# One plain float32 matmul per block for the output half of the experts, in place of three on high and low parts

### What is the reference?

```python
x = x + ga * _L0_attn_ref(h, ...)
...
out = silu(xf @ Ws1 + bs1) @ Ws2 + bs2                 # layer 0, shared expert
for e in range(E):                                      # E = 8, two of them weighted per token
    h = silu(xf @ We1[e] + be1[e]) @ We2[e] + be2[e]
    out = out + sum(tg * (ti == e), -1)[:, None] * h
...
fc1 = gelu(einsum('ech,ehf->ecf', xt, moe_w1))          # layer 1, eight experts
fc2 = einsum('ecf,efh->ech', fc1, moe_w2)
```

### What was edited?

The output half of a block becomes one plain float32 matmul of the weights as loaded (tile wraw) and the activation as ScalarE wrote it (tile AF, a ring of six buffers). The high and low parts of the activation and of the second weights are gone, with the instructions that made them on ScalarE, VectorE and GpSimd. Since the output matmul now reads the loaded weights themselves, the load of an expert's weights waits for the last output matmul of the expert two before it, which used the same buffer. The scheduler's table has new durations (output 0.88 in place of 0.65, the weight tasks halved), so the order on the engines is another one too.

```diff
-        W1h, W1l, W2h, W2l = ([sb(f"{n}_{s}", [P, NJ0, P], F32R) for s in range(2)] for n in ("w1h", "w1l", "w2h", "w2l"))
-
-        AH = sb("AH", [P, RING, CH], F32R)
-        AL = sb("AL", [P, RING, CH], F32R)
+        W1h, W1l = ([sb(f"{n}_{s}", [P, NJ0, P], F32R) for s in range(2)] for n in ("w1h", "w1l"))
+
+        AF = sb("AF", [P, RING, CH])
...
-                          "activate:0.57 high:0.54 w_high:1.1"),
+                          "activate:0.57 w_high:0.55"),
...
-            task("activate", u, ("hidden", u), ("rest", u - NJ0) if u >= NJ0 else None)
-            if not by_vector(u):
-                task("high", highs(u) - 1, ("activate", u), ("output", u - RING) if u >= RING else None)
-            task("rest", u, ("high", highs(u) - 1) if not by_vector(u) else ("activate", u),
-                 ("output", u - RING) if u >= RING else None)
-            task("output", u, ("rest", u), ("gate", k - 2) if j == 0 and k >= 2 else None)
+            task("activate", u, ("hidden", u), ("output", u - RING) if u >= RING else None)
+            task("output", u, ("activate", u), ("gate", k - 2) if j == 0 and k >= 2 else None)
...
@@ SyncE, load of an expert's weights
                 if ex.q >= 2:
                     sp.wait_ge(w_split, ex.q - 1)
+                    sp.wait_ge(m_out, experts[ex.q - 2].last + 1)
...
@@ GpSimd
-                pool.wait_ge(w_hi, 2 * ex.q + 1)
-                nc.gpsimd.tensor_tensor(W1l[s][:, at, :], r1, W1h[s][:, at, :].bitcast(F32), ALU.subtract)
-                pool.wait_ge(w_hi, 2 * ex.q + 2)
-                note(nc.gpsimd.tensor_tensor(W2l[s][:, at, :], r2, W2h[s][:, at, :].bitcast(F32), ALU.subtract),
-                     w_split, ex.q + 1)
+                pool.wait_ge(w_hi, ex.q + 1)
+                note(nc.gpsimd.tensor_tensor(W1l[s][:, at, :], r1, W1h[s][:, at, :].bitcast(F32), ALU.subtract), w_split, ex.q + 1)
...
@@ ScalarE
                 nc.scalar.activation(W1h[s][:, at, :], r1, ACT.Copy).then_inc(w_hi, 1)
-                nc.scalar.activation(W2h[s][:, at, :], r2, ACT.Copy).then_inc(w_hi, 1)
...
-                if u >= NJ0:
-                    act.wait_ge(m_lo, u - NJ0 + 1)
+                if u >= RING:
+                    act.wait_ge(m_out, u + 1 - RING)
...
-                    nc.scalar.activation(A32[:, u % NJ0, :], PS[:, u % 2, :], ACT.Silu,
+                    nc.scalar.activation(AF[:, u % RING, :], PS[:, u % 2, :], ACT.Silu,
                                          bias=B1[:, 1 + st.ex.e, j:j + 1]).then_inc(m_act, 1)
...
-            def high(n):
-
-                u = own[n]
-                act.wait_ge(m_act, u + 1)
-                if u >= RING:
-                    act.wait_ge(m_out, u + 1 - RING)
-                nc.scalar.activation(AH[:, u % RING, :], A32[:, u % NJ0, :], ACT.Copy).then_inc(m_hi, 1)
...
@@ TensorE
-                pe.wait_ge(m_lo, u + 1)
-                mm(bank, W2h[ex.slot][:, a, :], AH[:, u % RING, :], start=(j == 0), stop=False)
-                mm(bank, W2l[ex.slot][:, a, :], AH[:, u % RING, :], start=False, stop=False)
-                mm(bank, W2h[ex.slot][:, a, :], AL[:, u % RING, :], start=False, stop=(j == ex.nj - 1)).then_inc(m_out, 1)
+                pe.wait_ge(m_act, u + 1)
+                mm(bank, WRAW[1][ex.q % 2][:, j * P:(j + 1) * P], AF[:, u % RING, :],
+                   start=(j == 0), stop=(j == ex.nj - 1)).then_inc(m_out, 1)
...
@@ VectorE
-            def rest(u):
...
-                V.tensor_tensor(AL[:, r, :], A32[:, u % NJ0, :], AH[:, r, :].bitcast(F32), ALU.subtract).then_inc(m_lo, 1)
```

More of the change, by code:

```diff
@@ L87, in adaln_two_layers @@
         RM = sb("RM", [P, 6144])
-        A32 = cut(RM, 0, NJ0 * CH).rearrange("p (j n) -> p j n", j=NJ0)
         WB = [cut(RM, 4096 + CH * n, CH) for n in range(4)]
@@ L182, in adaln_two_layers @@
             "b_ve b_rs b_xn b_tp b_h b_hh b_hl b_r1 b_rl b_lg b_d b_e b_t2 b_e2 b_g b_gt b_gtc")
-        (w_hi, w_split, m_hid, m_act, m_hi, m_hiv, m_lo, m_out, m_gated, m_acc, m_accv) = sems(
-            "w_hi w_split m_hid m_act m_hi m_hiv m_lo m_out m_gated m_acc m_accv")
+        (w_hi, w_split, m_hid, m_act, m_out, m_gated, m_acc, m_accv) = sems(
+            "w_hi w_split m_hid m_act m_out m_gated m_acc m_accv")
         (c_be, c_t, c_bk, c_x) = sems("c_be c_t c_bk c_x")
@@ L272, in wait_sum @@
                 eng.wait_ge(m_acc, pool_sums(k))
[L274 to L280, removed]
         def mg_before(k):
@@ L299, in adaln_two_layers @@
                          "c_bk:0.9 d_tp:1.8 d_tp2:0.9 d_tp3:0.9 d_fc:1.9 d_pj:1.9 d_bk:0.9 e_tp:0.9 e_qk:1.5 e_at:0.9 e_pj:1.3 e_tp2:0.9 "
-                         "e_lg:0.5 e_cn:0.5 e_gt:0.5 f_bk:0.9 mod_turn:1.0 mod_mm:2.6 hidden:0.65 output:0.65"),
+                         "e_lg:0.5 e_cn:0.5 e_gt:0.5 f_bk:0.9 mod_turn:1.0 mod_mm:2.6 hidden:0.65 output:0.88"),
             "ACT": stages("res_gate:0.3 a_h:0.8 a_yc:0.7 a_gel0:1.1 a_gel1:1.1 b_h:1.5 b_rl:0.7 b_e:0.3 b_e2:0.3 b_gtc:0.7 "
@@ L307, in adaln_two_layers @@
                           "e_n1:1.1 e_dd:2.2 e_ao:2.2 e_h1:2.3 e_n2:1.1 e_hl:0.7 e_d:0.4 e_cs:3.5 e_g:0.3 f_o:0.7 "
-                          "upper:3.0 small:1.5 mod_rows:2.0 rest:0.62 gate:0.65 sum_v:0.62"),
+                          "upper:3.0 small:1.5 mod_rows:2.0 gate:0.65 sum_v:0.62"),
             "POOL": stages("a_rs:1.1 a_ws:1.4 b_rs:1.1 d_rs:1.1 d_ht:2.6 d_rs2:1.1 d_rs3:1.1 e_rs:1.1 e_mod:2.6 e_rs2:1.1 e_rs3:1.1 f_x:2.6 "
-                           "w_rest:2.3 sum_p:1.25"),
+                           "w_rest:1.2 sum_p:1.25"),
             "SP": stages("raw:1.1 rows:0.6 spread:0.6"),
@@ L381, in adaln_two_layers @@
         for ex in experts:
-            task("raw", ex.q, ("w_rest", ex.q - 2) if ex.q >= 2 else None)
+            task("raw", ex.q, ("w_rest", ex.q - 2) if ex.q >= 2 else None, ("output", experts[ex.q - 2].last) if ex.q >= 2 else None)
             task("w_high", ex.q, ("output", experts[ex.before].last) if ex.before >= 0 else None,
@@ L396, in took @@
                 t = t / 2
-            if name == "rest" and by_vector(n):
-                t = t + 0.4
             return t
@@ L607, in rests_of @@
                 r1 = WRAW[0][ex.q % 2][:, 0:ex.nj * P].rearrange("p (m j) -> p j m", j=ex.nj)
-                r2 = WRAW[1][ex.q % 2][:, 0:ex.nj * P].rearrange("p (j m) -> p j m", j=ex.nj)
-                pool.wait_ge(w_hi, 2 * ex.q + 1)
-                nc.gpsimd.tensor_tensor(W1l[s][:, at, :], r1, W1h[s][:, at, :].bitcast(F32), ALU.subtract)
-                pool.wait_ge(w_hi, 2 * ex.q + 2)
-                note(nc.gpsimd.tensor_tensor(W2l[s][:, at, :], r2, W2h[s][:, at, :].bitcast(F32), ALU.subtract),
-                     w_split, ex.q + 1)
+                pool.wait_ge(w_hi, ex.q + 1)
+                note(nc.gpsimd.tensor_tensor(W1l[s][:, at, :], r1, W1h[s][:, at, :].bitcast(F32), ALU.subtract), w_split, ex.q + 1)
             def add_up(k):
@@ L728, in activate @@
                 if st.ex.layer == 0:
-                    nc.scalar.activation(A32[:, u % NJ0, :], PS[:, u % 2, :], ACT.Silu,
+                    nc.scalar.activation(AF[:, u % RING, :], PS[:, u % 2, :], ACT.Silu,
                                          bias=B1[:, 1 + st.ex.e, j:j + 1]).then_inc(m_act, 1)
                 else:
-                    nc.scalar.activation(A32[:, u % NJ0, :], PS[:, u % 2, :], ACT.Gelu_apprx_tanh).then_inc(m_act, 1)
-            own = [u for u in range(len(blocks)) if not by_vector(u)]
-            def high(n):
-                u = own[n]
-                act.wait_ge(m_act, u + 1)
-                if u >= RING:
-                    act.wait_ge(m_out, u + 1 - RING)
-                nc.scalar.activation(AH[:, u % RING, :], A32[:, u % NJ0, :], ACT.Copy).then_inc(m_hi, 1)
+                    nc.scalar.activation(AF[:, u % RING, :], PS[:, u % 2, :], ACT.Gelu_apprx_tanh).then_inc(m_act, 1)
             def st_mod_tw(_):
@@ L793, in st_e_l2 @@
                                      bias=COL[:, L2B:L2B + 1]).then_inc(e_hh, 1)
-            run("ACT", res_gate=st_res_gate, activate=activate, high=high, w_high=lambda q: highs_of(experts[q]), a_h=st_a_h, a_yc=st_a_yc,
+            run("ACT", res_gate=st_res_gate, activate=activate, w_high=lambda q: highs_of(experts[q]), a_h=st_a_h, a_yc=st_a_yc,
                 a_gel0=lambda c: st_a_gel(c, 0), a_gel1=lambda c: st_a_gel(c, 1), b_h=st_b_h,
@@ L935, in output @@
                 ex, bank = st.ex, 2 + st.k % 2
-                a = ex.at + j
                 if j == 0 and st.k >= 2:
                     pe.wait_ge(m_gated, st.k - 1)
-                pe.wait_ge(m_lo, u + 1)
-                mm(bank, W2h[ex.slot][:, a, :], AH[:, u % RING, :], start=(j == 0), stop=False)
-                mm(bank, W2l[ex.slot][:, a, :], AH[:, u % RING, :], start=False, stop=False)
-                mm(bank, W2h[ex.slot][:, a, :], AL[:, u % RING, :], start=False, stop=(j == ex.nj - 1)).then_inc(m_out, 1)
+                pe.wait_ge(m_act, u + 1)
```

(4 more changed lines are left out.)

### What did one profiled run look like?

How to read it: one execution, slowest core, us unless ns; L and a number is a source line. 1 busy time by engine, 2 the same in 40 slices (tenths; PEclk the granted TensorE clock), 3 DMA queues, 4 the chain that set the end, 5 groups by cost and what they waited for, 6 DMA issues and landing times.

```text
span 537.6 us, 6621 instructions
## 1 busy us (share of the span) xinstructions
PE 447.6 (83%) x1819; PEld 317.7 (59%) x1819; DVE 459.9 (86%) x1158; ACT 377.1 (70%) x632; POOL 250.1 (47%) x194
## 2 busy tenths in 40 slices
PE   3459899899999999877978998797689765769994
PEld 3224466676667665555657886555556544646863
DVE  6995678895679998998997689998998999878896
ACT  1035498688877995887678998857689555459980
POOL 2044002553345513763685458527766746351451
PEclk9969899999999998999999999989889898679998
DMA  4521002232212112301121221013133111013323
GB/s 125 121 103 40 1 1 68 73 99 69 64 28 104 51 41 60 99 22 39 59 78 41 78 89 49 20 41 101 40 98 97 61 38 62 1 40 98 120 94 101
DMA packets 30606, 35.11 MB, mean 65 GB/s; under 512 B 7650, under 2 KB 17322, under 8 KB 30570
## 3 DMA queue, kind: packets, MB, share of 16 engines
q1 hardware_dynamic: 30570, 34.70, 21.7%
HBM read 33.51 MB, written 1.18 MB: 65 GB/s over the span
## 4 chain that ended last, share of the span: by engine, by line
PE 44%; DVE 42%; issue 7%; POOL 3%; ACT 2%; DMA 1%; DVEq 0%; ACTq 0%; POOLq 0%
PE PS L812 42%; DVE AL L1300 12%; DVE XN L1092 5%; DVE ST L1073 3%; PE PS L817 2%; DVE RM L1324 1%; DVE MV L1076 1%; DVE RM L1326 1%; DVE AH L1296 1%; DVE RB L1347 1%; ACT RM L729 1%; DVE RB L1412 1%; DVE I L1264 1%; DVE RB L1225 1%; DVE Hl L1240 1%
## 5 line engine op out<-in xcount | busy, mean ns | idle before, releaser
L1300 DVE TENSOR_TENSOR AL<-RM,AH 128x512 fp32r<-128x512 f32 x208 | 181.7, 895 | 27.5 <-ACT AH L742 26.0
L619 POOL TENSOR_TENSOR ACC<-ACC,RM 128x512 f32<-128x512 f32 x53 | 82.4, 1557 | 109.2 <-DVE RM L1324 77.9
L729 ACT ACTIVATE RM<-PS,B 128x512 f32<-128x512 f32 x144 | 97.5, 683 | 39.4 <-PE PS L812 29.9
L742 ACT ACTIVATE AH<-RM 128x512 fp32r<-128x512 f32 x184 | 115.1, 630 | 6.0 <-PE PS L812 1.9
L812 PE MATMUL PS<-AH,w2h 128*128 128x512 f32 x208 | 93.2, 448 | 27.6 <-DVE AL L1300 24.9
L812 PE MATMUL PS<-Hh,w1h 128*128 128x512 f32 x208 | 91.0, 438 | 9.1 <-ACT RM L732 4.2
L812 PE MATMUL PS<-AL,w2h 128*128 128x512 f32 x208 | 84.2, 405 | 0.0
L812 PE MATMUL PS<-AH,w2l 128*128 128x512 f32 x208 | 83.8, 403 | 0.0
L812 PE MATMUL PS<-Hl,w1h 128*128 128x512 f32 x208 | 83.5, 401 | 0.0
L812 PE MATMUL PS<-Hh,w1l 128*128 128x512 f32 x208 | 83.3, 400 | 0.0
L584 POOL TENSOR_TENSOR RS<-VE,MH 128x4 f32<-128x4 f32 x32 | 39.7, 1241 | 81.9 <-DVE VE L1084 64.5
(11 more groups left out here) (214 smaller groups left out, 696.8 us busy)
## 6 DMA issues: line engine op xcount, KB each, us to landing
RM<-gate_rows SPq DMA_DIRECT2D x64, 256.0 KB, 3.2
wraw<-in_L_ffn_We_dram SPq DMA_DIRECT2D x32, 256.0 KB, 2.8
wraw<-in_L_ffn_moe_w_dram SPq DMA_DIRECT2D x32, 128.0 KB, 2.1
X<-in_L_attn_x3d_dram SPq DMA_DIRECT2D x4, 256.0 KB, 3.0
wraw<-in_L_ffn_Ws_dram SPq DMA_DIRECT2D x4, 256.0 KB, 2.8
out_dram<-X SPq DMA_DIRECT2D x4, 256.0 KB, 3.0
RM<-in_L_wmod_dram SPq DMA_DIRECT2D x2, 384.0 KB, 3.8
LW<-in_L_attn_W_dram SPq DMA_DIRECT2D x2, 256.0 KB, 3.3
```

The costliest lines, as they stand in the source:

```text
L619: note(nc.gpsimd.tensor_tensor(ACC[:, tk(st.c)], ACC[:, tk(st.c)], MG[k % 2], ALU.add), m_acc, pool_sums(k))
L729: nc.scalar.activation(A32[:, u % NJ0, :], PS[:, u % 2, :], ACT.Silu, bias=B1[:, 1 + st.ex.e, j:j + 1]).then_inc(m_act, 1)
L742: nc.scalar.activation(AH[:, u % RING, :], A32[:, u % NJ0, :], ACT.Copy).then_inc(m_hi, 1)
L1300: V.tensor_tensor(AL[:, r, :], A32[:, u % NJ0, :], AH[:, r, :].bitcast(F32), ALU.subtract).then_inc(m_lo, 1)
```

### How fast was the old version?

| | before |
|---|---|
| time, median of 3 runs (lowest to highest) | 539.49 us (537.52 to 540.93) |
| the profiled execution, its own time | 539.35 us |
| its span in the profile | 537.6 us |
| mean granted TensorE clock | 0.949 |
| busy TensorE, its weight loads | 447.6 us (83%), 317.7 us (59%) |
| busy VectorE, ScalarE, GpSimd | 459.9 us (86%), 377.1 us (70%), 250.1 us (47%) |
| the chain that ended last | TensorE 44%, VectorE 42%, issue 7% |

### What was expected?

The bound was taken to alternate between TensorE and VectorE over most of the span. First 60 us, plus 446 of TensorE work (410.8 before), less 10 for the clock, plus 20 idle, gave 516 us, range 500 to 537.

### What happened to the run time?

New time over old: 0.9482, so faster.

The changed kernel takes 511.79 us (median of 4 runs, 510.32 to 512.62) against 539.96 us for the kernel before beside it: a ratio of 0.9482, 95% interval 0.9443 to 0.9521, so 28 us or 5.2% faster.

What follows compares the result with a forecast made beforehand.

Steps and rivals of the forecast that it cites:

- One plain matmul takes 0.86 us, 0.17 us more per block, 35 us more on TensorE: Output half of all 208 blocks: plain matmul 0.86 us against 0.69 us for three passes, adding 35 us, all on TensorE.
- 10 us less TensorE busy time from a denser stretch at a higher clock: Stretch from 360 to 480 us, at clock 0.87: should become denser and be granted more clock, taking 10 us off.
- 20 us of idle time left behind the first 60 us: Of 66.8 us TensorE idle time behind 60 us, 20 stay, for the start of layer 1's routing and the tail.
- The stretches that TensorE already fills get slower by some 10 us, the others return 35: Stretches filled by TensorE lose some 10 us; those filled by VectorE return some 35 us.
- The weights' load, which now waits for the last output two experts back, costs little: Layer 1: an expert's about 6 us of TensorE work against about 5 us of load, copy and subtraction; little expected.
- The other side: only the waits of TensorE for the subtraction, 25 us, come back, so 549 us: Layer 1's chains long by latency: 25 us back against 35 more matmul, about 549 us; slower by over 1%: chance 0.13.

### Why was the prediction right, and where its steps missed?

516 us was forecast and 511.79 us measured, inside the range of 500 to 537 us. The change made the kernel 28 us faster for this reason: VectorE's 208 subtractions, 181.7 us of busy time, were what held the kernel before. With them alone taken out (the third pass took the high part again), the order of instructions left as it was, the kernel took 493.85 us, 46 us less. Taking all the splitting away, in the changed kernel's order and with three fp32r passes left, gave 486.46 us, 51.5 us less. The plain matmul then costs 24 us of that. How the 46 us split in the kernel before between VectorE's load and the wait of each output half for its subtraction, no run shows.

That 516 us came so close is in part luck. The sum is one of the profile's span, which came out as 508.5 us, and two misses in it partly cancel: behind the first 60 us TensorE's busy time was forecast 12.8 us too long and its idle time 5.3 us too short.

- **One plain matmul takes 0.86 us, 0.17 us more per block, 35 us more on TensorE.** The size of a block is right: starts 1.55 us apart after, against six passes of 0.23 us before. The sum over 208 blocks was taken whole onto the path, and there it was mis-sized: with everything else equal, the plain matmul raised TensorE's busy time by 29.2 us (431.7 to 460.9) and the time by 24 us; in the kernel before, with the splitting left in, it raised the busy time by 30.8 us and the time by 18 us. TensorE's idle time took up some of it (in the changed kernel it was 53.0 us with three passes and 47.6 us with one plain matmul). The rest, 6 us between 35 and 29.2, stays open; no run settled it.
- **10 us less TensorE busy time from a denser stretch at a higher clock.** Right in direction, too small: with all the splitting gone and three passes kept, TensorE's busy time fell by 15.9 us (447.6 to 431.7) at a granted clock of 0.980 in place of 0.949; with the change it is 0.979. These two mis-sized terms, some 6 us each, make up nearly all of the 12.8 us: TensorE's busy time behind 60 us was forecast as 436 us and came out as 423.2 us.
- **20 us of idle time left behind the first 60 us.** It was 448.5 - 423.2 = 25.3 us, 16.6 us of it behind 360 us, where the forecast had put all of it. This miss took back 5.3 of the 12.8 us.
- **The stretches that TensorE already fills get slower by some 10 us, the others return 35.** This held, in direction and nearly in size. From 60 to 200 us TensorE was busy for 95% of the time before. At 200 us the experts of the changed kernel were behind: 65 activations had started against 68 before, and the 66th started 6.4 us later (200.6 against 194.2 us). From there to the end the changed kernel was 35.5 us faster. The 10 us left out that the first stretch had something to gain as well: with all the splitting gone and three passes kept, the 66th activation started at 190.2 us, and with VectorE's subtractions alone gone at 189.4 us. So the plain matmul cost 10.4 us up to there, and the relief returned 4.0 us.
- **The weights' load, which now waits for the last output two experts back, costs little.** It was argued, not isolated. After the change the waits of TensorE that end on ScalarE's expert activation or on GpSimd's weight part add up to 7.4 us (6.0, 0.4 and 1.0), but transfers are 5% of the chain that ended last in place of 1%. How much of that the later load costs stays open; no run took it away.
- **The other side: only the waits of TensorE for the subtraction, 25 us, come back, so 549 us.** This path did not come true, as the wait was no measure of what the subtractions cost: 46 us with them alone gone. The 208 subtractions, put back on the changed kernel on a constant tile with nobody waiting for them, took 27 us back (538.70 us); waiting for their activations as well, they took another 22 us (559.17 us). ScalarE's 184 copies, put back alone, took 11 us (520.94 us).

Layer 1 is where the price is small and the relief large. With 64 of the 208 blocks, what lies behind the start of its experts holds only 3.7 of the 24 us that the plain matmul cost, and 20.8 of the 46 us that the subtractions were worth.

### What carries over to other kernels?

When one engine's long matmul is traded for another engine's preparation, price both sides apart, and look at the preparation's load on the engine that the dependent chains also need, not at the wait that the trace shows for it: here a wait of 25 us stood for 46 us. TensorE's busy time is not fixed by its matmuls: with the same 1819 records it fell by 15 us (447.6 to 432.8) once the other engine was free, partly through the clock. Even from 60 to 200 us, where it was busy for 95% of the time, 71 activations had started at the end in place of 68. An instruction that waits at a fixed place in an engine's order costs what stands behind it, here 22 us beside the 27 us of the load itself, in an order that was made without it.

### What did the runs show of the hardware?

The subtraction takes very different times by what GpSimd does when it starts. In the kernel before (duration ns min/median/max, first and last start):

```profile
L1300 DVE TENSOR_TENSOR AL<-RM,AH x208: 674/685/2020, 68.4 to 525.5; 128x512 fp32r<-128x512 f32 x104
```

The mean of the 208 was 895 ns at a median of 685 ns. By the start and end of each instruction in this trace, the 130 subtractions that started while no GpSimd instruction was running took 674 to 694 ns each, also the 36 of them during which one started. The 78 that started while one was running took 1247 ns on average, and 53 of them took over 700 ns. With the constant tile on the changed kernel it was the same: 674 to 693 ns for 131, 1276 ns on average for 77.

A group that the change doesn't touch, VectorE's low part of the layer input, is one of the groups by line of the kernel before, with mean 1082 ns:

```profile
L1240 DVE TENSOR_TENSOR Hl<-H,Hh 128x512 fp32r<-128x512 f32 x8 | 8.7, 1082 | 0.0
```

and of the kernel after, with mean 688 ns:

```profile
L1207 DVE TENSOR_TENSOR Hl<-H,Hh 128x512 fp32r<-128x512 f32 x8 | 5.5, 688 | 8.1 <-ACT Hh L666 4.9 <-ACT Hh L761 3.2
```

GpSimd's additions of 128x512 likewise went from a mean of 1557 ns to 1292 ns. That the subtractions lengthen GpSimd's work is shown: the changed kernel's 160 GpSimd instructions were busy for 180.8 us, for 215.3 us with the subtractions on a constant tile put back, and for 181.0 us with ScalarE's copies put back.

The Trainium skill, "SBUF — State Buffer", section "SBUF: two separate sides", has a VectorE operation with two inputs in SBUF and a GpSimd operation that reads SBUF take one shared pair of ports as an exclusive lock: whichever starts first holds it for its whole instruction. The traces agree in the times above, as only subtractions that started behind a running GpSimd instruction were long; that the ports are the reason, no run here shows. What follows for the change is that removing one engine's operations also made the other's cheaper.
